# A new order for the end of a gated linear-attention layer, and first layer norms ahead of the branch

### What is the reference?

```python
x = x + attn(layernorm(x))
x = x + ffn(layernorm(x))
# attn, per head (16 heads of 64):
q, k, v = silu(causal_conv4(x @ W_qkv.T));  q, k = l2norm(q) / 8, l2norm(k)
S = S * exp(g_t) + outer(k_t, v_t * beta_t);  o_t = q_t @ S      # over time
out = (o * rsqrt(mean(o * o) + 1e-6) * silu(x @ W_z.T)) @ W_out.T
# ffn: W_real, W_imag unfolded once from small factors
out_real = x_real @ W_real.T - x_imag @ W_imag.T + bias_real
out_imag = x_real @ W_imag.T + x_imag @ W_real.T + bias_imag
```

### Which lines change?

The end of the last tile is put in a new order. Two feed-forward chunks of the tile before (2 and 3) leave the last tile's fourth step (`held`) and stand in halves between the instructions of its groups 6 and 7. Group 7 uses the bank `pG` instead of `pO`. The output sums of chunks 2 and 3 use `pO`, `pG` and `pA` instead of ring banks. The norm of groups 6 and 7 and its product go in halves of the rows. The bias of the last tile's feed-forward part is a product of a row of ones with the bias row, in place of an addition on VectorE. Its results are stored in halves. At the start the first tile's layer norms and the first weight loads move ahead of the branch, as do three loads of constants.

```diff
+    def held(self, u, k):
+        return u == self.nt - 1 and k == 3
...
+    last_banks = {(2, 0): pO, (2, 1): pG, (3, 0): pA[:, 0:512], (3, 1): pA[:, 512:1024]}
...
+            if u == NT - 1:
+                pe.wait_ge(sem("c_bias"), 16)
+                pe.matmul(ps, ones, biasb[0:1, hf * 512:(hf + 1) * 512].rearrange(
+                    "p (b e) -> p e b", e=16), start=True, stop=False)
...
-                if k >= 2 and late is not None:
+                if k >= 2 and late is not None and not p.held(u, k):
                     ffn(late, 2 * k - 4)
...
         u = NT - 1
+        ffn_half(u - 1, 2, 0)
         sums(u, 2)
+        ffn_half(u - 1, 2, 1)
+        ffn_half(u - 1, 3, 0)
         decay(u, 6)
+        state(u, 6)
+        ffn_half(u - 1, 3, 1)
         decay(u, 7)
-        parts = [(c, hf, out_bank(u, c, hf)) for c in range(2) for hf in range(2)]
-        for c, hf, ps in parts:
-            out_part(u, c, hf, ps, 0, 4)
+        ps00, ps01 = out_bank(u, 0, 0), out_bank(u, 0, 1)
+        out_part(u, 0, 0, ps00, 0, 4)
+        out_part(u, 0, 1, ps01, 0, 4)
         qk(u, 6)
-        state(u, 6)
+        state(u, 7, pG)
+        ps10, ps11 = out_bank(u, 1, 0), out_bank(u, 1, 1)
+        out_part(u, 1, 0, ps10, 0, 4)
+        out_part(u, 1, 1, ps11, 0, 4)
+        attend(u, 6)
         qk(u, 7)
-        attend(u, 6)
-        for c, hf, ps in parts:
-            out_part(u, c, hf, ps, 4, 6)
-        state(u, 7)
-        attend(u, 7)
+        out_part(u, 0, 0, ps00, 4, 6)
+        out_part(u, 0, 1, ps01, 4, 6)
+        out_part(u, 1, 0, ps10, 4, 6)
+        out_part(u, 1, 1, ps11, 4, 6)
+        attend(u, 7, pG)
+        ps20 = out_bank(u, 2, 0)
+        out_part(u, 2, 0, ps20, 0, 6)
         sums(u, 3)
-        for c, hf, ps in parts:
-            out_part(u, c, hf, ps, 6, 8)
-        outproj(u, 2)
-        ffn(u, 0)
+        ps21 = out_bank(u, 2, 1)
+        out_part(u, 2, 1, ps21, 0, 6)
+        out_part(u, 0, 0, ps00, 6, 8)
+        out_part(u, 0, 1, ps01, 6, 8)
+        out_part(u, 1, 0, ps10, 6, 8)
+        out_part(u, 1, 1, ps11, 6, 8)
+        out_part(u, 2, 0, ps20, 6, 8)
+        out_part(u, 2, 1, ps21, 6, 8)
         outproj(u, 3)
-        ffn(u, 1)
-        ffn(u, 2)
-        ffn(u, 3)
+        for c in range(4):
+            ffn(u, c)
...
-        square(u, 7)
-        norms(u, 3)
+        square(u, 7, pG)
+        norms_half(u, 0)
+        norms_half(u, 1)
...
+        add_ffn(u - 1, 2)
         gate_norm(u, 2)
+        chain(u, 6)
+        add_ffn(u - 1, 3)
         scores(u, 6)
-        chain(u, 6)
+        chain(u, 7, pG)
         scores(u, 7)
         gate_z(u, 6)
-        chain(u, 7)
-        gate_z(u, 7)
-        gate_norm(u, 3)
+        gate_z(u, 7, pG)
+        gate_norm_half(u, 0)
+        gate_norm_half(u, 1)
         add_out(u, 0)
-        add_out(u, 1)
+        add_half(u, 1, 0)
         ln2_norm(u, 0, True)
-        add_bias(u, 0)
-        add_out(u, 2)
+        add_half(u, 1, 1)
+        add_half(u, 2, 0)
         ln2_norm(u, 1, True)
-        add_bias(u, 1)
+        add_half(u, 2, 1)
+        add_half(u, 3, 0)
+        ln2_norm(u, 2, True)
+        add_half(u, 3, 1)
         add_ffn(u, 0)
-        add_out(u, 3)
-        ln2_norm(u, 2, True)
-        add_bias(u, 2)
+        ln2_norm(u, 3, True)
         add_ffn(u, 1)
-        ln2_norm(u, 3, True)
-        add_bias(u, 3)
         add_ffn(u, 2)
         add_ffn(u, 3)
...
+    vector_first()
+    scalar_first()
+    nc.gpsimd.wait_ge(sem("x2"), 16)
+    for i in range(1, NW):
+        nc.gpsimd.dma_start(out=wr[i], in_=d_w[K_ + i]).then_inc(sem(f"wload32_{i}"), 16)
     with nc.If(half < 1):
         programs(Plan(0, SPLIT))
```

More of the change, by code:

```diff
@@ L276, in build_program @@
     mv = [sb(f"s_mv{i}", [73, 1024]) for i in range(2)]
+    ones = sb("s_ones", [1, 128])
     S_f = sb("s_S", [128, 8, 64], F32)
@@ L492, in suffix, with state @@
                       ).then_inc(sem("pe_suffix"), 1)
-        def state(u, i):
+        def state(u, i, ps=pO):
             a, k = 8 * u + i, 8 * p.o(u) + i
@@ L497, in state @@
             pe.wait_ge(sem("v_kt"), a + 1)
-            if k > 0:
+            if ps is pG:
+                pe.wait_ge(sem("v_gam"), u + 1)
+            elif k > 0:
                 pe.wait_ge(sem("v_og"), k)
@@ L504, in state @@
                 for par in range(2):
-                    ins = pe.matmul(pO[par * 64:par * 64 + 64, col * 64:(col + 1) * 64],
+                    ins = pe.matmul(ps[par * 64:par * 64 + 64, col * 64:(col + 1) * 64],
                                     kt[a % NR][:, c, par * 64:par * 64 + 64],
@@ L509, in state, with attend @@
             ins.then_inc(sem("pe_state"), 1)
-        def attend(u, i):
+        def attend(u, i, ps=pO):
             k, a = 8 * p.o(u) + i, 8 * u + i
@@ L515, in attend @@
             pe.wait_ge(sem("v_sb"), k + 1)
+            if ps is pG:
+                pe.wait_ge(sem("v_chain"), 4 * k + 4)
             if u > 0:
@@ L519, in attend @@
                 for par in range(2):
-                    pe.matmul(pO[par * 64:par * 64 + 64, chunk(c)],
+                    pe.matmul(ps[par * 64:par * 64 + 64, chunk(c)],
                               vt[a % NR][:, c, par * 64:par * 64 + 64],
@@ L527, in attend @@
                     s_in = S_0[rows, i, :] if c == 0 else Sb[k % 2][rows, c - 1, :]
-                    ins = pe.matmul(pO[rows, chunk(c)], s_in, eb[rows, i, chunk(c)],
+                    ins = pe.matmul(ps[rows, chunk(c)], s_in, eb[rows, i, chunk(c)],
                                     start=False, stop=(c == 3),
@@ L550, in out_part @@
                     pe.wait_ge(sem("v_gated"), 4 * p.o(u) + cc // 2 + 1)
+                if u == NT - 1 and c == 2 and hf == 0 and cc == 6:
+                    pe.wait_ge(sem("v_gated"), 4 * p.o(u) + 5)
                 if c == 0 and hf == 0 and p.o(u) == 0:
@@ L558, in out_bank @@
         def out_bank(u, c, hf):
+            if u == NT - 1 and c >= 2:
+                if (c, hf) == (2, 0):
+                    pe.wait_ge(sem("v_og"), 8 * NOWN - 1)
+                elif (c, hf) == (2, 1):
+                    pe.wait_ge(sem("v_og"), 8 * NOWN)
+                else:
+                    pe.wait_ge(sem("a_r"), 8 * NOWN + 1)
+                return last_banks[(c, hf)]
             return ring(("out", u, c, hf), "v_x2", 8 * p.o(u) + 2 * c + hf + 1)
@@ L575, in unfold, with ffn_half, ffn @@
             ins.then_inc(sem("pe_unfold"), 1)
-        def ffn(u, c):
+        def ffn_half(u, c, hf):
             n = 4 * p.o(u) + c
-            pe.wait_ge(sem(f"x2turn{n % 2}"), 16 * (n // 2 + 1))
-            if n == 0:
+            if hf == 0:
+                pe.wait_ge(sem(f"x2turn{n % 2}"), 16 * (n // 2 + 1))
+            if n == 0 and hf == 0:
                 pe.wait_ge(sem("v_unfold"), 4)
                 pe.wait_ge(sem("a_unfold"), 4)
[L583 to L588, removed]
+            ps = ring(("ffn", u, c, hf), "v_y", 2 * n + hf + 1)
+            if u == NT - 1:
+                pe.wait_ge(sem("c_bias"), 16)
+                pe.matmul(ps, ones, biasb[0:1, hf * 512:(hf + 1) * 512].rearrange(
+                    "p (b e) -> p e b", e=16), start=True, stop=False)
+            for dk in range(8):
+                ins = pe.matmul(ps, ln2T[n % 2][:, dk, :], wbig[:, dk, hf * 512:(hf + 1) * 512],
+                                start=(dk == 0 and u < NT - 1), stop=(dk == 7))
+            ins.then_inc(sem("pe_ffn"), 1)
+        def ffn(u, c):
+            ffn_half(u, c, 0)
+            ffn_half(u, c, 1)
         for m in range(4):
@@ new lines, in tensor_program, with rstd @@
+        out_part(u, 1, 0, ps10, 6, 8)
+        out_part(u, 1, 1, ps11, 6, 8)
+        out_part(u, 2, 0, ps20, 6, 8)
+        out_part(u, 2, 1, ps21, 6, 8)
+        outproj(u, 3)
+        for c in range(4):
+            ffn(u, c)
+    def rstd(bn, done, val):
+        act = nc.scalar
+        act.activation(out=bn[:, :, 14:15], in_=bn[:, :, 13:14], func=AF.Ln,
+                       bias=EPS5).then_inc(sem(done), 1)
+        act.wait_ge(sem(done), val + 1)
+        act.activation(out=bn[:, :, 15:16], in_=bn[:, :, 14:15], func=AF.Exp,
+                       scale=-0.5).then_inc(sem(done), 1)
@@ new lines, in scalar_first, with first_rstd, first_copy @@
+    def scalar_first():
+        act = nc.scalar
+        def first_rstd(m):
+            act.wait_ge(sem("v_stat"), 2 * m + 2)
+            rstd(bnA[:, m:m + 1, :], "a_rstd", 2 * m)
+        def first_copy(m):
+            act.wait_ge(sem("pe_first"), m + 1)
+            act.copy(out=lnxT[0][:, :, chunk(m)],
+                     in_=pR[m].bitcast(BF16).rearrange("p (a b) -> p a b", a=8)
+                     ).then_inc(sem("a_first"), 1)
+        act.wait_ge(sem("v_init"), 1)
+        first_rstd(0)
+        first_rstd(1)
+        first_copy(0)
+        first_copy(1)
+        first_rstd(2)
+        first_rstd(3)
+        first_copy(2)
+        first_copy(3)
@@ L760, in scalar_program @@
         NPRE, NOWN, NT = p.npre, p.nown, p.nt
```

(122 more changed lines are left out.)

### What does the profiler show before the change?

The page is one execution under the profiler, slowest core; times in us unless marked ns, Lnnn a source line. Parts: engine busy times, 40 slices in busy tenths (PEclk is TensorE's granted clock), DMA queues, the critical chain, the costliest instruction groups (busy, mean ns, idle before and its releaser), DMA issues.

```text
span 778.0 us, 16646 instructions; the slowest of 8 cores (758.0 to 778.0 us)
## 1 busy us (share of the span) xinstructions
PE 665.7 (86%) x4562; PEld 300.5 (39%) x4562; DVE 409.3 (53%) x871; ACT 360.2 (46%) x566; POOL 126.7 (16%) x216
## 2 busy tenths in 40 slices
PE   0699599799897995799989899979999999997476
PEld 0344244344343442344434444434443444443122
DVE  3477046255254353154675555766654466663375
ACT  1455165355364462265556663454646536454100
POOL 3211001001001001033343212202303202321000
PEclk9999799999999999799999999989999999998779
DMA  6999977966957969979999593473756627355013
GB/s 147 244 171 208 225 154 151 219 149 178 192 142 206 179 137 184 178 157 194 203 203 207 118 224 95 89 172 79 170 149 180 140 61 139 60 107 190 0 45 119
DMA packets 157426, 119.88 MB, mean 154 GB/s; under 512 B 120076, under 2 KB 121374, under 8 KB 157328
## 3 DMA queue, kind: packets, MB, share of 16 engines
q1 hardware_dynamic: 143792, 93.76, 53.6%
q0 software_dynamic: 13536, 24.97, 17.4%
HBM read 87.51 MB, written 15.32 MB: 132 GB/s over the span
## 4 chain that ended last, share of the span: by engine, by line
PE 62%; DMA 9%; issue 8%; ACT 8%; DVE 7%; SPq 4%; DVEq 1%; ACTq 0%
PE pRG L407 29%; PE pRG L421 14%; DMA s_vt<-s_v 5%; PE pRG L553 5%; PE pRG L586 5%; DMA s_kt<-s_k 3%; SPq L1794 3%; PE pO L505 2%; ACT L824 2%; PE pA L470 1%; PE pG L449 1%; PE pG L433 1%; ACT s_v L824 1%; SPq L1815 1%; PE pO L520 1%
## 5 line engine op out<-in xcount | busy, mean ns | idle before, releaser
L407 PE MATMUL pRG<-s_lnxT,s_w 128*128 128x512 bf16 x1408 | 344.6, 390 | 2.3 <-ACT s_v L824 1.8
L407 PEld LDWEIGHTS pRG<-s_lnxT,s_w 128*128 128x128 bf16 x1408 | 130.9, 100 | 154.5 <-issue 16.2
L421 PE MATMUL pRG<-s_pre,s_diag 128*128 128x512 bf16 x608 | 160.0, 386 | 13.4 <-DVE s_pre L1123 7.6
L1123 DVE CAST s_pre<-pRG 128x512 bf16<-128x512 f32 x76 | 52.7, 693 | 159.8 <-PE pRG L407 159.2
L421 PEld LDWEIGHTS pRG<-s_pre,s_diag 128*128 128x128 bf16 x608 | 56.8, 100 | 82.4 <-issue 25.8
L802 ACT CAST s_pre<-pRG 128x512 bf16<-128x512 f32 x76 | 44.4, 585 | 92.5 <-PE pRG L407 92.5
L824 ACT ACTIVATE s_v<-pRG 128x512 bf16<-128x512 f32 x64 | 37.8, 597 | 80.0 <-DMA s_vt<-s_v 43.5
L1231 DVE TENSOR_TENSOR s_kt<-s_kt,s_ekT 128x512 bf16<-128x512 bf16 x64 | 42.8, 697 | 35.1 <-DMA s_kt<-s_k 34.2
L505 PE MATMUL pO<-s_vt,s_kt 128*64 128x64 bf16 x512 | 20.7, 204 | 41.5 <-DMA s_vt<-s_v 36.4
L1628 POOL TENSOR_SCALAR_AFFINE_SELECT s_dsb<-s_dsb 128x1024 bf16<-128x1024 bf16 x24 | 27.4, 1140 | 163.7 <-ACT s_dsb L897 163.7
L586 PE MATMUL pRG<-s_wbig,s_ln2T 128*128 128x512 bf16 x192 | 47.2, 404 | 7.7 <-DVE s_x L1316 5.0
(11 more groups left out here) (133 smaller groups left out, 732.3 us busy)
## 6 DMA issues: line engine op xcount, KB each, us to landing
s_w<-wscr SPq DMA_DIRECT2D x144, 256.0 KB, 3.2
s_x<-x SPq DMA_DIRECT2D x16, 512.0 KB, 6.2
s_w<-wcat POOLq DMA_DIRECT2D x32, 256.0 KB, 8.1
wscr<-s_w SPq DMA_DIRECT2D x32, 256.0 KB, 8.6
y<-s_x SPq DMA_DIRECT2D x12, 512.0 KB, 3.0
s_xa<-x SPq DMA_DIRECT2D x10, 512.0 KB, 6.1
s_xa<-x POOLq DMA_DIRECT2D x10, 512.0 KB, 5.9
s_x<-x POOLq DMA_DIRECT2D x8, 512.0 KB, 6.1
```

The source lines that it names most:

```text
L407: ins = pe.matmul(ps, wr[i % NW][:, chunk(dc)], lnxT[u % 2][:, dc, :], start=(dc == 0), stop=(dc == 7))
L421: ins = pe.matmul(ps, dg[:, cc, chunk(tap)], pre[:, i % NB, tap:tap + 512], start=(tap == 0), stop=(tap == 3))
L1123: dve.tensor_copy(out=pre[:, i % NB, 3:515], in_=pR[p.bank[(u, cc)]]).then_inc(sem("v_pre"), 1)
```

### How fast was the old version?

| | before |
|---|---|
| time, median of 3 runs | 781.64 us (778.41 to 783.33) |
| the profiled execution, its time | 779.55 us |
| its span (slowest core, core 1) | 778.0 us |
| spans of the 8 cores | 758.0 to 778.0 us; even cores 758.0 to 763.5, odd cores 768.9 to 778.0 |
| busy: TensorE, VectorE, ScalarE, GpSimd | 665.7, 409.3, 360.2, 126.7 us |
| chain that ended last | TensorE 62%, DMA 9%, issue 8%, ScalarE 8%, VectorE 7% of the span |

### What did the forecast say?

The prediction took a chain of short waits, not any engine's total, to bound the kernel where the change acts; 4 + 7 + 7 + 4.9 + 4 = 27 us off 781.6 gave 755 us, range 746 to 768.

### Did it help?

Change in run time: -2.8%.

The changed kernel takes 759.02 us, the median of 4 runs (756.86 to 768.69), against 780.99 us for the kernel before: a ratio of 0.972, 95% interval 0.9676 to 0.9765. Every ratio here leaves out executions in which the cores of one die ran at a lower clock than the others and single ones more than 1.5% above the fastest of their kernel, which leaves two of four for the kernel with the bias on VectorE.

What follows compares the result with a forecast made beforehand.

Steps and rivals of the forecast that it cites:

- Holding two feed-forward chunks back: End, before the stretch from 720 to 740 us: holding two chunks of about 3.6 us pulls everything behind forward about 7 us.
- A second bank for group 7, and the norm in halves: Last tile's end: group 7's chain need not follow group 6's output; with halved norm, 7 us before the last gated product.
- The bias off VectorE: Last feed-forward part: four bias additions of 1.23 us leave VectorE, gaining 4.9 us.
- one feed-forward chunk instead of two behind the last norm: Very end: last norm comes earlier without ring-bank waits, one chunk follows instead of two taking 8.53 us; 4 us or more.
- the added bias products are small: Last feed-forward part on TensorE: the products replacing VectorE's bias additions were called small and given no cost in the sum.
- Layer norms ahead of the branch: Start: norms begin when inputs land, but VectorE and ScalarE pay the branch gap, about 7 us, afterwards; estimated gain 4 us.
- The strongest way to the other side: Start: code fetched late among weight loads, TensorE waits some 10 us longer, the end only swaps waits; 788 us.

### Why was the prediction right in sum and wrong in one term?

The forecast was 755 us, in a range from 746 to 768; the kernel took 759.02 us. The main cause of the gain is the new order of the last tile's groups 6 and 7: on the odd cores, which set the time before, the stretch from the last `v` activation to the first gated output product fell from 41.4 to 42.2 us to 26.6 us. That short stretch shows in the trace of the whole change, it stays (26.3 us) when the start alone is undone, and it grows to 32.8 to 33.5 us or to 29.3 to 31.0 us when one part of the new order is undone.

*Holding two feed-forward chunks back, so that they fill idle time later, 7 us.* Right. With the two chunks alone put back in their old place, the stretch took 32.8 to 33.5 us, 6.2 to 6.9 us more. By the rows of core 1 about 5 us of that are waits that the chunks fill, and about 2 us TensorE's clock, which stays at 1.00 with them and falls to 0.50 behind the empty waits; the forecast had no term for the clock.

*A second bank for group 7, and the norm in halves, 7 us.* Right in sum, a little too small: 41.4 to 42.2 us less 32.8 to 33.5 us leaves 8 to 9 us that the held chunks don't explain. With group 7 alone back in the old bank 2.7 to 4.4 us were lost: 2.7 us of waits, and the rest, on three of the four odd cores, the clock that fell behind them. From the end of the last product of the sums of squares to the first gated product the time fell from 3.96 to 2.57 us on every odd core, which is the norm in halves. What is left, 2 to 4 us, no run took apart, but the rows name what fits it. Three waits of TensorE before (core 1), for the scores, for group 6's chain and for the squares of group 7's output, make 3.6 us; they stand on every odd core, are gone in the changed kernel, and stay gone with group 7 back in the old bank:

```profile
721.68 0.40 PE L481 MATMUL pA<-s_q,s_k 64*128 64x128 bf16 x8 [1.31 <-DVE s_dsb L1247]
...
723.30 0.41 PE L520 MATMUL pO<-s_dsb,s_vt 128*64 128x128 bf16 x8 [1.22 <-DVE s_Sb L1275]
...
732.22 0.58 PE L541 MATMUL pA<-s_osq,s_bones 128*128 128x512 bf16 x1 [1.11 <-ACT s_osq L906]
```

So by this estimate the rest is the new order of the products between the steps. TensorE's granted clock in the stretch is 1.00 after and was 0.53 to 0.93 in the 10 us windows from 702 us on before (core 1).

*The bias off VectorE, 4.9 us, and one feed-forward chunk instead of two behind the last norm, 4 us; "the added bias products are small".* This is the step that failed. It took VectorE and the last norm for what sets the pace behind the first gated product, and the products that replace the additions for next to nothing. Behind the first gated product the odd cores took 37.7 to 40.0 us before and 38.0 to 40.0 us after: nothing came. In the new order TensorE sets the pace there: its last 24 us on core 1 have no gap, and the eight bias products stand in that row, 1.07 us each, because they read the bias row with a stride. With the bias row read in order a product took 0.39 us, and this stretch 33.1 to 33.9 us: the strided read cost 4 to 7 us. With the bias added on VectorE again, 4.9 us of additions, the stretch took 32.6 to 33.1 us. So in the new order the additions cost the path no more than the products that replace them, even read in order, and crediting the exchange with 4.9 us was wrong as well; what the stretch would take with neither was not tried. The rest of the new order does bring 5 to 7 us behind the gated product (37.7 to 40.0 us before, 32.6 to 33.1 us with the additions kept), which is what the strided products took away.

*Layer norms ahead of the branch, 4 us.* About right on the odd cores: the first convolution product came 2.8 us earlier on core 1 and 3.1 to 4.8 us on the other odd cores. On the even cores nothing came (first convolution product at 26.8 to 27.6 us before, 26.6 to 27.7 us after); they show no wait at the branch, and so there was no gap to move. The forecast made no difference between the two. The reason given for counting so little, that the gap at the branch is then paid behind the norms, held: VectorE's wait of 11 us ahead of the work turned into one of 6.14 us behind it on core 1, and ScalarE got one of 4.83 us. With the start alone put back the whole time was 762.17 us, a ratio of 0.9703 against 0.972, so this gain is not resolved in the whole time.

*The strongest way to the other side, a late code fetch that holds TensorE up by 10 us.* It didn't come: VectorE's 6.14 us are there, but TensorE's wait ahead of its first convolution was 1.46 us on core 1 and less on the other odd cores.

Taken together, on the odd cores 3 to 5 us at the start, 15 us up to the first gated product and about nothing behind it make 18 to 20 us of the 22 us measured; the rest lies in the long middle, whose length differs by some microseconds between cores. So it is in part luck that the sum of 27 us came so near: a third of it, 8.9 us, stayed out, and a few microseconds that nobody forecast came from the middle. The new banks of the output sums, the results stored in halves and the new spacing of the transposes were not undone alone.

### What carries over to other kernels?

Work that can wait is worth most where an engine stands between short dependent steps: two chunks of products moved there saved 6 to 7 us, some 2 us of it because the clock stayed up. Before an operation is moved from one engine to another, ask which of the two sets the pace in that stage, and price the moved operation with the access pattern that it will have there: a one-row product with a stride cost 1.00 us, as much as four or five full ones in the same row. A stage that "gains nothing" can hide a gain and a loss of equal size; undoing the parts one by one shows both.

### What did the runs show of the hardware that was not expected?

A product of one row of ones with 512 bf16 values read 32 bytes apart took 1.07 us, the same with neighbouring values 0.39 us, as long as the record of one product of 128 rows (0.38 us; in a row, where records overlap, the steps are 1.00, 0.32 and 0.23 us). The strided one didn't follow TensorE's clock: 1.07 us at a granted clock of 0.50 and of 1.00 alike, on all four odd cores, where the ordered one took 0.58 and 0.39 us.

The branch costs only the cores that take the second program. On core 1 (odd) VectorE waits 6.14 us and ScalarE 4.83 us behind the work that now precedes the branch, on all odd cores 4.7 to 6.1 and 4.2 to 5.2 us; on the even cores both go on without such a wait. VectorE's timeline of core 0, changed kernel:

```profile
17.08 0.81 DVE L1124 TENSOR_SCALAR s_lnx<-s_x,s_bnA 128x1024 bf16<-128x1024 f32 x1 [0.86 <-ACT s_bnA L810]
17.81 1.89 DVE L1180 TENSOR_TENSOR s_diag<-s_i128f,s_cw 128x512 bf16<-128x512 f32 x3
```

The Trainium skill (Runtime: NRT & Kernel Launch, "Instruction fetch mechanics") says that instructions are fetched ahead in sequence and that a taken branch to a page outside that window waits for a DMA fetch. The trace agrees: 6.14 us on the core whose program lies further on, none on the other. The DMA queues for instructions moved packets at 24.6, 25.4 and 26.7 us on core 1, just before VectorE (27.30 us) and ScalarE (28.24 us) went on, and none on core 0 before 25.0 us.

The even cores lost part of what their end gained. On core 0 the stretch to the gate fell from 42.1 to 26.5 us, but between the first convolution and the last `v` it became 10 us longer, nearly all of it near 90 us, where a convolution waits for its input; cores 2, 4 and 6 lost 3 to 6 us in the same row. What TensorE and GpSimd waited for near 90 us on core 0 (waits: total, times, longest us):

```profile
POOL s_w L1682 <- DMA wscr<-s_w: 18.1, 3, 16.0
PEld pRG L429 <- issue: 11.0, 3, 10.4
PE pRG L429 <- DVE s_pre L1228: 9.9, 1, 9.9
```

A weight load waits 16.0 us for the store of the weights that its buffer held; before, the same wait was 9.67 us. With the same start and only the bias row of the end read in order, core 0 had no such loss (first convolution to last `v`: 649.5 us, before 648.6 us, changed 658.8 us). So the new start alone doesn't bring it; what sets it off was not tried.
